# Cross-attention keys: one packed load per stack slot, or separate loads for each unit

## The chip, the cores and the metric

The kernel runs on one core of a Trainium2 chip. The metric is the device time of one execution in microseconds. Engines are TensorE (PE in the profile, its weight loads PEld), VectorE (DVE), ScalarE (ACT), GpSimd (POOL), and SyncE (SP), which here issues every DMA of the kernel.

## The reference

One decoder block in float32: causal self-attention, cross-attention to a short context, and a feed-forward part, each behind a layer norm and with a residual. B = 4 batches, L = 1024 tokens, D = 256, 16 heads of 16, context of 154 tokens, F = 1024.

```python
nx = _ln(x, ln1_scale, ln1_bias)
qkv = nx @ W_qkv
ctx = _attend(q, k, v, causal)
x = x + ctx @ W_self_out
nx = _ln(x, ln2_scale, ln2_bias)
q = _heads(nx @ W_q, B, L)
kv = encoder_output @ W_kv          # 154 rows per batch
ctx = _attend(q, k, v, None)        # softmax over 154 keys
x = x + ctx @ W_cross_out
nx = _ln(x, ln3_scale, ln3_bias)
return x + relu(nx @ W1 + b1) @ W2 + b2
```

## The kernel before

Five stages follow one another, each written out by hand in the program of every engine, with semaphores between them:

- **A** (to about 170 us): layer norm and the q, k, v products of the self-attention, and from the context the keys and values of the cross-attention. Results go to DRAM: q_parts, k_parts, v_aug, and kx_parts, vx_aug for the context.
- **SA**, the causal self-attention (to about 600 us): 16 units (v0 = 0 to 15), four to a batch, each of four heads; 12 steps (`SA.NS`) a unit.
- **C** (about 600 to 684 us): output projection of SA, residual, layer norm, the q product of the cross-attention. It runs over 4 batches and two halves hf of 512 tokens. In each half SP issues, in `sums_c`, a store of the sum (x1_dram, L533) and the loads of the next batch's x and self_ctx (L347, L517, tile vst_mem), and in `products_c` two stores of qx_parts (L554).
- **XA**, the cross-attention (about 684 to 860 us): again 16 units, four to a batch, 4 steps (`XA.NS`) a unit.
- **E** (to the end): output projection, residual, layer norm, feed-forward.

*Stacks.* An operand of the attention is held as a high and a low part (float32r), so that a score matmul has q and k rows stacked over the partitions: 16 rows each of the parts, for two groups j, and two rows for the negated row maximum. There are four slots w = v0 % 4 with a tile q_st[w] and a tile k_st[w], each [128, 2, 1024]. `load_stacks(a, v0, b, sides)` fills one side of a slot by four DMAs: for each j one of 32 partitions (two parts) and one of 16 partitions; all are issued at L417. In SA a slot is filled anew for every unit, for q and k. In XA the keys of a unit are only 154 wide. Before, kx_parts holds the keys of all four batches side by side, 256 columns each (154 of keys, the rest zeros, out of the tile partsx), so that one filling of k_st[w] brings the keys of the units w, w + 4, w + 8 and w + 12; `keys_of` picks the columns. The columns beyond 154 are multiplied in the score matmuls too and must hold finite numbers: POOL sets them to zero in `spare_keys(w)` (L1484) once SA has done with the slot, and SP waits for that (`k_spare`) before it loads.

*Order on SP around the change.* During the last two units of SA: `ahead_c` (store and loads of batch 0 and 1, then the key loads of slots 0 and 1), the last store of self_ctx, and when this has landed the key loads of slots 2 and 3. Then stage C: for b = 0, 1 and both halves `sums_c(b + 1, hf)` and `products_c(b, hf)`; then the q loads of unit 0, and the rest of C with the q loads of units 1, 2 and 3 between. SP issues in program order, one DMA after the other, and a wait holds all behind it.

*Order on TensorE in stage C.* In `dense_c(b)`, for each half: transposes, the projection of the next batch (`project_c`, L818, which waits for vst_mem), two q products (L627). In the last three of the eight halves the row maxima of XA's units 0 and 1 are put between these (`max_tile`, L653; VectorE reduces at L1123). The first of them, at the end of the projection of batch 3's second half, waits in `stack_in[0]` for the q and k loads of unit 0.

Of the kernel before, what the change touches and what calls it, by code (L numbers as in the profile page):

```python
# [12 lines left out]
P = 128  # L13
# [5 lines left out]
def decoder_block_kernel(  # L19
# [33 lines left out]

    kx_parts = dram("kx_parts", (2, NPART, P, 2 * P * B), F32)
# [11 lines left out]
    with ExitStack() as ctx:  # L66
# [63 lines left out]
        with ExitStack() as room:  # L130
# [17 lines left out]
            partsx = sb_room("partsx", [P, KC, NPART, 2 * P], F32R)  # L148
# [61 lines left out]
        class Attention:  # L210
# [9 lines left out]
            def __init__(self, n, causal, nk, nkb, qp, kp_dram, v_dram, out_dram, s_banks, acc, m_banks,  # L220
# [33 lines left out]
                self.stack_in = [sem(f"{n}_stack_in{w}") for w in range(4)]  # L254
                self.v_in = [sem(f"{n}_v_in{c}") for c in range(2)]
# [66 lines left out]
        def keys_of(a, v):  # L322
            width = a.nkb * P
            at = 0 if a.causal else width * (v // 4)
            return k_st[v % 4][:, :, at:at + width]
# [19 lines left out]
        def _(sp):  # L345
# [27 lines left out]
            def store_a(b, more, ahead, then=None):  # L373
# [17 lines left out]
                for c in range(2):  # L391
                    sp.wait_ge(A.lo_ready, 10 + 10 * b + 8 + c + 1)
                    sp.dma_start(one(kx_parts, c).rearrange("u s p t -> p (u s) t")[:, :, 2 * P * b:2 * P * b + 2 * P],
# [8 lines left out]
            sp.wait_ge(ones_ok, 7)  # L402
# [4 lines left out]
            def load_stacks(a, v0, b, sides="qk"):  # L407

                w, u = v0 % 4, v0 // 2 + 2 * b
                for side, st, src in (("q", q_st, a.q_dram), ("k", k_st, a.k_dram)):  # L410
                    for j in range(2):
                        for r, first, count, repeated in RUNS[side] if side in sides else ():
                            rows = one(src, u).rearrange("u s (g j d a) t -> d (u s) g j (a t)", g=2, j=2, d=DK)[:, :, w % 2, j]
                            rows = (rows[:, first:first + 1].to_broadcast([DK, count, 2 * L]) if repeated
                                    else rows[:, first:first + count])
                            p0 = HALF * j + DK * r
                            sp.dma_start(st[w][p0:p0 + DK * count, :, :].bitcast(F32),  # L417
                                         rows.rearrange("d s (i t) -> d s i t", i=2)).then_inc(a.stack_in[w], 16)
# [118 lines left out]
            def ahead_c():  # L537
                for hf in range(2):
                    sums_c(0, hf, True)
                sp.wait_ge(k_spare, 2)  # L540
# [6 lines left out]
            for v in range(2, 4):  # L547
                sp.wait_ge(k_spare, v + 1)
                load_stacks(XA, v, 0, "k")
# [7 lines left out]
            for b in range(B - 2):  # L557
                for hf in range(2):
                    sums_c(b + 1, hf, True)
                    products_c(b, hf)  # L560
            for s in range(4):
                sp.wait_ge(C.parts_stored[s], 16 + 16)
# [53 lines left out]
        def _(pe):  # L616
# [23 lines left out]
            def max_tile(a, v0, b, n, ring):  # L640
# [4 lines left out]
                if n == 0:  # L645
                    pe.wait_ge(a.stack_in[w], 16 * 8 * (v0 // 4 + 1) if a.causal else 16 * 4 * (v0 // 4 + 2))
# [106 lines left out]
            def attention(a, ahead):  # L753
                pe.sem_inc(a.pv_done, PROBS_STEPS)

                def scores(v0, b, s, i):
# [4 lines left out]
                    if s == 0 and i == 0:  # L761
                        pe.wait_ge(a.rows_in[v0 % 2], 4 * 16 * (v0 // 2 + 2 * b + 1))
                    pe.wait_ge(a.exp_done, 4 * (a.NS * v + s) + i + 1)
# [155 lines left out]
        def _(act):  # L919
# [29 lines left out]
            def dense_a(b, more):  # L949
# [20 lines left out]
                for c in range(2):  # L970
                    act.wait_ge(px_stored[c], 16 * b + 16)
                    high(A, 10 * b + 8 + c, partsx[:, c, 0, 0:LX], bank[:, 2 + c, 0:LX])
# [13 lines left out]
            act.wait_ge(ones_ok, 7)  # L986
# [90 lines left out]
        def _(dve):  # L1077
# [6 lines left out]
            dve.memset(partsx[:, :, :, LX:2 * P].rearrange("p c s t -> p (c s) t").bitcast(F32), 0.0).then_inc(ones_ok, 1)  # L1084
# [482 lines left out]
```

## Time and profile before

| | us |
|---|---|
| median of three runs | 1098.93 |
| the three runs | 1099.86, 1089.19, 1098.93 |
| the profiled execution | 1099.86 |
| its span, first to last instruction | 1098.1 |
| TensorE busy | 1008.1 |
| VectorE busy | 784.1 |
| ScalarE busy | 612.4 |
| GpSimd busy | 331.5 |

The profile comes from one execution. Its span is what the shares refer to; the time of the execution has 1.8 us around it. A busy TensorE includes matmuls at either of its two clocks (1.2 and 2.4 GHz); the granted clock is given as a share of the full one, 0.950 in the mean.

### The profile page before, as it was taken

What the parts mean: (1) busy time and instruction counts of PE and PEld (TensorE: products, weight loads), DVE (VectorE), ACT (ScalarE), POOL (GpSimd) and SP (SyncE); (2) the same over time, 40 slices, a digit from 0 to 9 for tenths busy, and PEclk for the clock granted to TensorE, in tenths of its full rate; (3) what the DMA queues carried; (4) which work ended last, traced back from release to release, by engine and by line L of the source; (5) the groups of instructions that cost most, each with busy time, mean ns of one, the idle gap of its engine ahead of it and who ended that gap; (6) DMA issues with size and microseconds to landing.
All of it is one profiled execution on the core that took longest, in us unless ns stands there. A gap on an engine that the chain in (4) does not pass through costs nothing.

```text
span 1098.1 us, 19967 instructions
## 1 busy us (share of the span) xinstructions
PE 1008.1 (92%) x7632; PEld 632.4 (58%) x7632; DVE 784.1 (71%) x1154; ACT 612.4 (56%) x1310; POOL 331.5 (30%) x516
## 2 busy tenths in 40 slices
PE   3968889999999999999999886999998899999997
PEld 3855655555555555555443553444443588888886
DVE  5746677999999999999422575788886855656561
ACT  4623327777777777777654222788887433323221
POOL 8311103323233222322332110011112554545453
PEclk9969999999999999999895997899999899999998
DMA  6885676353535444344015993444542111111100
GB/s 184 295 246 157 188 209 131 60 112 69 112 69 108 68 98 90 70 90 165 21 58 135 286 325 111 94 114 105 123 120 74 50 46 59 58 58 58 39 20 20
DMA packets 78639, 123.47 MB, mean 112 GB/s; under 512 B 11057, under 2 KB 52305, under 8 KB 73553
## 3 DMA queue, kind: packets, MB, share of 16 engines
q1 hardware_dynamic: 78544, 122.21, 43.0%
q8 instruction: 60, 0.98, 0.4%
q14 instruction: 35, 0.28, 0.1%
HBM read 71.96 MB, written 49.17 MB: 110 GB/s over the span
## 4 chain that ended last, share of the span: by engine, by line
PE 78%; DVE 11%; DMA 3%; issue 2%; POOL 2%; ACT 2%; SPq 2%; POOLq 0%; ACTq 0%; DVEq 0%
PE bank L784 18%; PE bank L765 17%; PE bank L653 11%; PE bank L635 8%; DVE mx L1123 8%; PE bank L636 7%; PE bank L637 7%; PE bank L818 2%; PE bank L661 2%; PE bank L627 2%; PE bank L622 1%; ACT probs L1015 1%; DMA vst_mem<-self_ctx 1%; DMA k_st<-k_parts 1%; SPq L417 1%
## 5 line engine op out<-in xcount | busy, mean ns | idle before, releaser
L1015 ACT ACTIVATE probs<-bank 128x512 f32<-128x512 f32 (+3 forms) x1024 | 457.2, 521 | 147.6 <-PE bank L765 141.9
L1123 DVE TENSOR_REDUCE mx<-bank 128x2 f32<-128x1024 f32 (+5 forms) x416 | 435.1, 1084 | 72.9 <-PE bank L653 35.4
L765 PE MATMUL bank<-q_st,k_st 64*128 64x512 f32 (+3 forms) x1024 | 302.3, 439 | 11.7 <-ACT probs L1015 7.5
L765 PEld LDWEIGHTS bank<-q_st,k_st 64*128 64x128 f32 x1024 | 141.9, 189 | 205.2 <-ACT probs L1015 179.6
L653 PE MATMUL bank<-k_st,q_st 62*128 62x154 f32 (+4 forms) x1280 | 229.0, 353 | 31.2 <-DVE mx L1123 20.1
L784 PE MATMUL bank<-probs,nx_mem 128*32 128x512 f32 (+3 forms) x2048 | 239.1, 545 | 0.2
L653 PEld LDWEIGHTS bank<-k_st,q_st 62*128 62x128 f32 x1280 | 145.9, 191 | 77.5 <-DVE mx L1123 58.3
L1454 POOL TENSOR_SCALAR_AFFINE_SELECT probs<-probs 128x256 f32<-128x256 f32 x256 | 103.9, 407 | 226.6 <-ACT probs L1015 226.3
L1533 POOL TENSOR_TENSOR hT_lo<-hT,hT_hi 128x512 fp32r<-128x512 f32 x64 | 93.1, 1475 | 91.9 <-DVE hT_hi L1349 91.9
L1463 POOL TENSOR_TENSOR oN<-oT,rs 128x256 f32<-128x256 f32 x64 | 40.6, 635 | 231.6 <-DVE rs L1207 231.6
L635 PE MATMUL bank<-nxT_lo,hT_hi 128*128 128x256 f32 x256 | 77.6, 303 | 17.7 <-issue 13.7
L936 ACT CAST probs<-bank 128x512 fp32r<-128x512 f32 x48 | 28.2, 587 | 106.1 <-PE bank L627 58.9
L1202 DVE STREAM_TRANSPOSE oT<-bank 128x512 f32<-128x512 f32 x64 | 45.7, 714 | 55.8 <-PE bank L784 55.4
L929 ACT ACTIVATE nxT<-bank,lnb_sb,lns_sb 128x512 f32<-128x512 f32 x48 | 35.0, 778 | 88.5 <-PE bank L622 88.5
L661 PE MATMUL bank<-below,eye 64*128 64x64 bf16 (+1 forms) x1024 | 82.7, 210 | 0.0
L1062 ACT ACTIVATE hT<-bank,b_sb 128x512 f32<-128x512 f32 x64 | 44.2, 690 | 68.8 <-PE bank L637 67.7
L1349 DVE CAST hT_hi<-hT 128x512 fp32r<-128x512 f32 x64 | 60.9, 965 | 26.8 <-ACT hT L1062 26.1
L636 PE MATMUL bank<-nxT_hi,hT_lo 128*128 128x256 f32 x256 | 76.1, 297 | 0.0
L637 PE MATMUL bank<-nxT_hi,hT_hi 128*128 128x256 f32 x256 | 76.0, 297 | 0.0
L784 PEld LDWEIGHTS bank<-probs,nx_mem 128*32 128x32 f32 x2048 | 42.6, 109 | 57.4 <-issue 37.1
L635 PEld LDWEIGHTS bank<-nxT_lo,hT_hi 128*128 128x128 f32 x256 | 53.0, 207 | 19.3 <-issue 19.3
L636 PEld LDWEIGHTS bank<-nxT_hi,hT_lo 128*128 128x128 f32 x256 | 53.2, 208 | 0.0
(119 smaller groups left out, 1260.6 us busy)
## 6 DMA issues: line engine op xcount, KB each, us to landing
xt<-in_x_dram SPq DMA_DIRECT2D x16, 512.0 KB, 5.9
q_parts<-probs SPq DMA_DIRECT2D x16, 512.0 KB, 6.7
k_parts<-probs SPq DMA_DIRECT2D x16, 512.0 KB, 4.0
q_st<-q_parts SPq DMA_DIRECT2D x32, 256.0 KB, 4.8
k_st<-k_parts SPq DMA_DIRECT2D x32, 256.0 KB, 6.6
qx_parts<-probs SPq DMA_DIRECT2D x16, 512.0 KB, 7.4
q_st<-qx_parts SPq DMA_DIRECT2D x32, 256.0 KB, 4.7
v_aug<-vst_mem SPq DMA_DIRECT2D x8, 544.0 KB, 4.4
```

The lines of the kernel that those rows point to most:

```text
L635: pe.matmul(dst, a_hi, b_lo, start=(j == 0), stop=False)
L636: pe.matmul(dst, a_lo, b_hi, start=False, stop=False)
L637: last = pe.matmul(dst, a_hi, b_hi, start=False, stop=(j == len(terms) - 1))
L653: last = pe.matmul(banks[:, j, keys * y:keys * y + keys], q_st[w][h0:h0 + KROWS, i, P * qb:P * qb + P], keys_of(a, v0)[h0:h0 + KROWS, i, k ...
L661: last = pe.matmul(banks[:, j, end - width:end], eye[h0:h0 + HALF, e0:e0 + P], below[h0:h0 + HALF, 0:width], start=False, stop=width == HALF)
L765: pe.matmul(bank[:, m, 0:n], keys_of(a, v0)[rows, i // 2, P * kb:P * kb + P], q_st[w][rows, i // 2, lo:lo + n], start=True, stop=True).the ...
L784: last = pe.matmul(bank[32 * i:32 * i + 32, a.acc[hf % a.AB], lo - HF * hf:lo - HF * hf + n], v_cur[w // 2][:, col:col + 32], probs[:, pt, ...
L1015: act.activation(probs[:, use % NPT, 0:n], bank[:, a.s_banks[use % a.SB], 0:n], ACT.Exp, scale=SCALE).then_inc(a.exp_done, 1)
L1123: dve.tensor_reduce(mx[:, par, part].rearrange("p (j y) -> p j y", j=2)[:, :, blocks.start:blocks[-1] + 1:blocks.step], banks[:, :, 0:len( ...
L1349: dve.tensor_copy(hT_hi[:, f, :], hT[:, f % HRING, :]).then_inc(h_hi, 1)
L1454: pool.affine_select(out=tri, in_=tri, compare_op=ALU.is_ge, fill=0.0, base=0, pattern=[[0, 2], [1, P]], channel_multiplier=-1).then_inc(a ...
L1533: pool.tensor_tensor(hT_lo[:, f, :], hT[:, f % HRING, :], hT_hi[:, f, :].bitcast(F32), ALU.subtract).then_inc(h_lo, 1)
```

## The change

kx_parts becomes one block per batch and pair of heads, 154 columns wide, without padding; partsx shrinks with it, and its memset and the waits for that memset go. Each XA unit gets key loads of its own: for each j two of 32 partitions x 154 columns (one for each i, as the DMA does not take both in one) and one of 16 partitions x 2 x 154, so six a unit and 96 in all, against 16 before. Those of units 0 to 3 stand where the packed ones stood. Those of units 4 to 15 are put into stage C, three units (18 DMAs) behind `products_c` of each of the first four halves, and count on a semaphore `keys_in`, for which TensorE waits ahead of unit 4. In k_st[w] the keys of a unit now lie in 512 columns in one piece. SP waits for SA's scores and no longer for POOL; POOL's zeroing moves behind SA, and TensorE waits for it ahead of XA's first score.

```diff
--- before.py
+++ after.py
@@ -50,8 +50,7 @@
     k_parts = dram("k_parts", (2 * B, NPART, P, L), F32)
     v_aug = dram("v_aug", (B, L, H * NV), F32)
     qx_parts = dram("qx_parts", (2 * B, NPART, P, L), F32)
-
-    kx_parts = dram("kx_parts", (2, NPART, P, 2 * P * B), F32)
+    kx_parts = dram("kx_parts", (2 * B, NPART, P, LX), F32)
     vx_aug = dram("vx_aug", (B, LX, H * NV), F32)
     self_ctx = dram("self_ctx", (2 * B, P, L), F32)
...
@@ -145,7 +144,7 @@
             cx = sb_room("cx", [KPX, 2, D])
             cxT = sb_room("cxT", [P, KC, LX])
             cxT_hi, cxT_lo = sb_room("cxT_hi", [P, KC, LX], F32R), sb_room("cxT_lo", [P, KC, LX], F32R)
-            partsx = sb_room("partsx", [P, KC, NPART, 2 * P], F32R)
+            partsx = sb_room("partsx", [P, KC, NPART, LX], F32R)
             vstx = sb_room("vstx", [KPX, 2, H, NV])
 
...
@@ -252,6 +251,8 @@
                 self.diag = [s for s in range(self.NS) if causal and P * self.steps[s][1] >= HF * self.steps[s][0]]
                 self.ND = 2 * len(self.diag)
                 self.stack_in = [sem(f"{n}_stack_in{w}") for w in range(4)]
+                if not causal:
+                    self.keys_in = sem(f"{n}_keys_in")
                 self.v_in = [sem(f"{n}_v_in{c}") for c in range(2)]
                 self.m_ready = sem(f"{n}_m_ready")
...
@@ -320,9 +321,9 @@
 
 
         def keys_of(a, v):
-            width = a.nkb * P
+            width = 2 * a.nkb * P
             at = 0 if a.causal else width * (v // 4)
-            return k_st[v % 4][:, :, at:at + width]
+            return k_st[v % 4][:, :, :].rearrange("p i t -> p (i t)")[:, at:at + width].rearrange("p (i t) -> p i t", i=2)
 
         def unit_banks(a, use, ring):
...
@@ -390,7 +391,7 @@
                     load_ctx(b + 1)
                 for c in range(2):
                     sp.wait_ge(A.lo_ready, 10 + 10 * b + 8 + c + 1)
-                    sp.dma_start(one(kx_parts, c).rearrange("u s p t -> p (u s) t")[:, :, 2 * P * b:2 * P * b + 2 * P],
+                    sp.dma_start(one(kx_parts, 2 * b + c).rearrange("u s p t -> p (u s) t"),
                                  partsx[:, c].bitcast(F32)).then_inc(px_stored[c], 16)
                 sp.wait_ge(v_evac, 2 + 5 * b + 5)
...
@@ -399,7 +400,6 @@
             for hf in range(2):
                 sp.wait_ge(A.nx_ready, hf + 1)
                 load_x(A, x, 1, hf)
-            sp.wait_ge(ones_ok, 7)
             for b in range(B - 3):
                 store_a(b, True, True)
 
@@ -407,15 +407,21 @@
             def load_stacks(a, v0, b, sides="qk"):
 
                 w, u = v0 % 4, v0 // 2 + 2 * b
-                for side, st, src in (("q", q_st, a.q_dram), ("k", k_st, a.k_dram)):
+                for side, st, src, n in (("q", q_st, a.q_dram, L), ("k", k_st, a.k_dram, a.nk)):
                     for j in range(2):
                         for r, first, count, repeated in RUNS[side] if side in sides else ():
                             rows = one(src, u).rearrange("u s (g j d a) t -> d (u s) g j (a t)", g=2, j=2, d=DK)[:, :, w % 2, j]
-                            rows = (rows[:, first:first + 1].to_broadcast([DK, count, 2 * L]) if repeated
+                            rows = (rows[:, first:first + 1].to_broadcast([DK, count, 2 * n]) if repeated
                                     else rows[:, first:first + count])
                             p0 = HALF * j + DK * r
-                            sp.dma_start(st[w][p0:p0 + DK * count, :, :].bitcast(F32),
-                                         rows.rearrange("d s (i t) -> d s i t", i=2)).then_inc(a.stack_in[w], 16)
+                            into = a.stack_in[w] if a.causal or side == "q" or v0 < 4 else a.keys_in
+                            if side == "k" and not a.causal and count > 1:
+                                for i in range(2):
+                                    sp.dma_start(keys_of(a, v0)[p0:p0 + DK * count, i, 0:n].bitcast(F32),
+                                                 rows[:, :, n * i:n * i + n]).then_inc(into, 16)
+                            else:
+                                sp.dma_start((st[w] if side == "q" else keys_of(a, v0))[p0:p0 + DK * count, :, 0:n].bitcast(F32),
+                                             rows.rearrange("d s (i t) -> d s i t", i=2)).then_inc(into, 16)
 
             def load_values(a, v0, b):
                 c = v0 % 4 // 2
@@ -537,7 +543,7 @@
             def ahead_c():
                 for hf in range(2):
                     sums_c(0, hf, True)
-                sp.wait_ge(k_spare, 2)
+                sp.wait_ge(SA.st_ready, 4 * SA.NS * (4 * B - 2))
                 for v in range(2):
                     load_stacks(XA, v, 0, "k")
...
@@ -545,7 +551,6 @@
 
 
             for v in range(2, 4):
-                sp.wait_ge(k_spare, v + 1)
                 load_stacks(XA, v, 0, "k")
 
             def products_c(b, hf):
@@ -558,6 +563,8 @@
                 for hf in range(2):
                     sums_c(b + 1, hf, True)
                     products_c(b, hf)
+                    for v in range(3):
+                        load_stacks(XA, 4 + 6 * b + 3 * hf + v, 0, "k")
             for s in range(4):
                 sp.wait_ge(C.parts_stored[s], 16 + 16)
...
@@ -643,7 +650,12 @@
                 blocks, k0, keys, _ = a.tiles[n]
                 use, banks = a.tile_use(v, n), unit_banks(a, a.tile_use(v0, n), ring)
                 if n == 0:
-                    pe.wait_ge(a.stack_in[w], 16 * 8 * (v0 // 4 + 1) if a.causal else 16 * 4 * (v0 // 4 + 2))
+                    if a.causal:
+                        pe.wait_ge(a.stack_in[w], 16 * 8 * (v0 // 4 + 1))
+                    else:
+                        pe.wait_ge(a.stack_in[w], 16 * 6 + 16 * 4 * (v0 // 4 + 1))
+                    if not a.causal and v0 == 4:
+                        pe.wait_ge(a.keys_in, 16 * 6 * (4 * B - 4))
                 if v0 or n >= ring:
                     pe.wait_ge(a.m_free, use - ring + 1)
                 for y, (i, qb) in enumerate(divmod(x, 8) for x in blocks):
@@ -760,6 +772,8 @@
                     m = a.s_banks[(4 * (a.NS * v0 + s) + i) % a.SB]
                     if s == 0 and i == 0:
                         pe.wait_ge(a.rows_in[v0 % 2], 4 * 16 * (v0 // 2 + 2 * b + 1))
+                        if not a.causal and v0 == 0:
+                            pe.wait_ge(k_spare, 4)
                     pe.wait_ge(a.exp_done, 4 * (a.NS * v + s) + i + 1)
                     rows = slice(HALF * (i % 2), HALF * (i % 2) + HALF)
...
@@ -969,7 +983,7 @@
                     values_a(b, hf, 1)
                 for c in range(2):
                     act.wait_ge(px_stored[c], 16 * b + 16)
-                    high(A, 10 * b + 8 + c, partsx[:, c, 0, 0:LX], bank[:, 2 + c, 0:LX])
+                    high(A, 10 * b + 8 + c, partsx[:, c, 0, :], bank[:, 2 + c, 0:LX])
                 act.wait_ge(vx_stored, 16 * b + 16)
                 act.wait_ge(v_ready, 5 * b + 5)
                 for kb in range(2):
@@ -983,7 +997,7 @@
             for k in range(KC):
                 act.copy(wv_hi[:, k, :], wqkv_sb[:, k, 2 * D:3 * D]).then_inc(w_high_a, 1)
             act.wait_ge(w_in, 16 * 8)
-            act.wait_ge(ones_ok, 7)
+            act.wait_ge(ones_ok, 6)
             scaled(A, 0, 0, 0, 0)
             for k in range(KC):
...
@@ -1081,7 +1095,6 @@
             dve.memset(vstx[:, :, :, DK:NV].rearrange("p k h e -> p (k h) e"), 1.0).then_inc(ones_ok, 1)
             dve.memset(mx[:, :, :, :].rearrange("p a b c -> p (a b c)"), LOWEST).then_inc(ones_ok, 1)
             dve.memset(nx_mem[:, 2 * VCOLS - 32 + NV:2 * VCOLS], 0.0).then_inc(ones_ok, 1)
-            dve.memset(partsx[:, :, :, LX:2 * P].rearrange("p c s t -> p (c s) t").bitcast(F32), 0.0).then_inc(ones_ok, 1)
 
             for ph, k in ((A, 10), (C, 2)):
...
@@ -1179,7 +1192,7 @@
                     for j in range(2):
                         between(hf, 10 + j)
                 for c in range(2):
-                    low(A, 10 * b + 8 + c, partsx[:, c, :, 0:LX], bank[:, 2 + c, 0:LX])
+                    low(A, 10 * b + 8 + c, partsx[:, c], bank[:, 2 + c, 0:LX])
 
             moments_a(0, 0)
...
@@ -1477,25 +1490,21 @@
                 sequence(pool, a, slot)
 
 
-
-            def spare_keys(w):
+            def ahead_c(step):
+
+                if step in (2, 6):
+                    pool.wait_ge(w_late, 16 * 4)
+                    order_heads(pool.tensor_copy, wqx_sb, wq_sb, step // 4, w_ordered)
+                if step in (11, 19):
+                    deviation(C, step // 16, step // 16)
+
+            attention(SA, ahead_c)
+
+
+            for w in range(4):
                 pool.wait_ge(SA.st_ready, 4 * SA.NS * (4 * B - 3 + w))
                 spare = k_st[w][:, :, :].rearrange("p i t -> p (i t)").rearrange("p (x t) -> p x t", t=2 * P)[:, :, LX:2 * P]
                 pool.memset(spare.bitcast(F32), 0.0).then_inc(k_spare, 1)
-
-            def ahead_c(step):
-
-                if step in (2, 6):
-                    pool.wait_ge(w_late, 16 * 4)
-                    order_heads(pool.tensor_copy, wqx_sb, wq_sb, step // 4, w_ordered)
-                if step in (7, 8, 15):
-                    spare_keys({7: 0, 8: 1, 15: 2}[step])
-                if step in (11, 19):
-                    deviation(C, step // 16, step // 16)
-
-            attention(SA, ahead_c)
-
-            spare_keys(3)
 
             def dense_c(b, more):
                 for hf in range(2):
```

## Rows read from the trace of the kernel before

**Rows 1.** The page: TensorE's busy time, and the DMA share in 40 slices.
```profile
PE 1008.1 (92%) x7632; PEld 632.4 (58%) x7632; DVE 784.1 (71%) x1154; ACT 612.4 (56%) x1310; POOL 331.5 (30%) x516
...
DMA  6885676353535444344015993444542111111100
```

**Rows 2.** The page: engines of the chain of work that ended last.
```profile
PE 78%; DVE 11%; DMA 3%; issue 2%; POOL 2%; ACT 2%; SPq 2%; POOLq 0%; ACTq 0%; DVEq 0%
```

**Rows 3.** Windows of stage C: busy us of PE, PEld, DVE, ACT, POOL, clock, DMA share, GB/s.
```profile
609.00:621.00 12.00, 8.01 (x34) 5.40 (x33) 7.01 (x21) 3.15 (x5) 1.21 (x2) 1.00 1.01 289
...
621.00:629.00 8.00, 8.00 (x23) 5.20 (x22) 3.73 (x11) 0.59 (x1) 0.52 (x2) 0.79 1.04 366
...
648.85:684.05 35.20, 24.34 (x112) 12.94 (x113) 20.38 (x35) 6.40 (x10) 1.56 (x4) 0.81 0.50 159
```

**Rows 4.** The chain from 603 us on, in order of time: start us, us, what.
```profile
603.55 0.54 SPq L417
...
607.76 0.58 SPq L417
...
608.39 0.42 SPq L533
...
609.41 10.78 DMA vst_mem<-self_ctx
```

**Rows 5.** Timeline of SP's queue: start us, us, line, operation, tiles, count.
```profile
584.50 17.29 SPq L479 DMA_DIRECT2D self_ctx<-oC  x2
...
610.32 1.15 SPq L554 DMA_DIRECT2D qx_parts<-probs  x2
...
626.39 0.36 SPq L533 DMA_DIRECT2D x_dram<-xn  x1
...
634.15 0.36 SPq L533 DMA_DIRECT2D x_dram<-xn  x1
...
638.79 3.70 SPq L417 DMA_DIRECT2D q_st<-qx_parts  x4
```

**Rows 6.** Timeline of the engines around stage C, with idle time before in brackets.
```profile
606.94 0.20 POOL L1395 TENSOR_TENSOR veps<-mv,eps_sb 128x4 f32<-128x4 f32 x1 [5.54 <-DVE mv L1103]
...
620.23 5.41 PE L818 MATMUL bank<-wso_sb,vst_mem 128*128 128x256 f32 x16 [3.99 <-DMA vst_mem<-self_ctx]
...
629.78 3.62 PE L818 MATMUL bank<-wso_sb,vst_mem 128*128 128x256 f32 x16
...
648.85 0.56 PE L653 MATMUL bank<-k_st,q_st 62*128 62x154 f32 x6
...
651.52 1.09 DVE L1123 TENSOR_REDUCE mx<-bank 128x6 f32<-128x924 f32 x1
...
684.05 0.66 PE L765 MATMUL bank<-q_st,k_st 64*128 64x512 f32 x3
```

**Rows 7.** Single lines of the kernel: ns of one, least/median/most, and first and last start.
```profile
L417 SPq DMA_DIRECT2D k_st<-kx_parts x16: 542/574/582, 579.3 to 607.8; - x16
...
L429 SPq DMA_DIRECT2D nx_mem<-vx_aug x16: 408/566/855, 683.6 to 814.6; - x16
...
L396 SPq DMA_DIRECT2D vx_aug<-vstx x4: 322/323/592, 46.2 to 166.4; - x4
...
L554 SPq DMA_DIRECT2D qx_parts<-probs x16: 359/370/2325, 610.3 to 683.2; - x16
...
L1484 POOL MEMSET k_st<- x4: 778/779/782, 543.3 to 600.6; 128x816 f32 x4
```

**Rows 8.** DMA issues: engine, count, KB each, median us from issue to landing.
```profile
k_st<-kx_parts SPq DMA_DIRECT2D x8, 256.0 KB, 7.1
...
q_st<-qx_parts SPq DMA_DIRECT2D x32, 128.0 KB, 4.8
```

**Rows 9.** SP's waits, first and last of 24 lines: us in total, times, longest.
```profile
SPq L417 <- PE bank L765: 185.7, 24, 18.8
...
SPq L66 <- PEq L66: 0.2, 1, 0.2
```

More of the change, by code:

```diff
@@ L1477, in attention @@
                 sequence(pool, a, slot)
-            def spare_keys(w):
-                pool.wait_ge(SA.st_ready, 4 * SA.NS * (4 * B - 3 + w))
-                spare = k_st[w][:, :, :].rearrange("p i t -> p (i t)").rearrange("p (x t) -> p x t", t=2 * P)[:, :, LX:2 * P]
-                pool.memset(spare.bitcast(F32), 0.0).then_inc(k_spare, 1)
             def ahead_c(step):
@@ L1496, in _ @@
             attention(SA, ahead_c)
-            spare_keys(3)
+            for w in range(4):
+                pool.wait_ge(SA.st_ready, 4 * SA.NS * (4 * B - 3 + w))
+                spare = k_st[w][:, :, :].rearrange("p i t -> p (i t)").rearrange("p (x t) -> p x t", t=2 * P)[:, :, LX:2 * P]
+                pool.memset(spare.bitcast(F32), 0.0).then_inc(k_spare, 1)
             def dense_c(b, more):
```

## The prediction

> **What bounds the kernel now.** I read the page's busy shares first [rows 1], then its slices over time, then the chain of work that ended last, and last the queue of SP beside TensorE in the one stage that the change touches.
>
> TensorE is busy 92% of the span and carries 78% of the chain that ended last [rows 1, 2]. So a change of loads can only matter where TensorE stops for one. In the slices the DMA engines are full in the 23rd and 24th (604 to 659 us) [rows 1]. That is stage C, the dense work between the two attentions. Its windows show it sharper: from 609 to 629 us the DMA share is about 1.0 at 289 to 366 GB/s, and TensorE has a gap in 609 to 621 [rows 3]. The chain in this stretch says who caused the gap. Eight key loads of L417 are issued back to back from 603.55 to 608.34, then the loads of the next batch, whose self_ctx takes 10.78 us to land [rows 4]; TensorE starts again at 620.23, after a gap of 4.0 us [rows 6].
>
> The reader should note in rows 4 what a load costs SP, quite apart from its transfer: 0.54 to 0.58 us of issue and a little to the next (608.39 - 603.55 = 4.84 us for eight), 0.60 us a piece. SP is one queue in program order. What stands behind these issues waits.
>
> **The change part by part.**
>
> *Fewer key bytes, more key issues.* Before, one slot w of k_st gets the keys of all four batches at once: 4 loads, 16 in all [rows 7], of 32 or 16 partitions x 8 KB, so 256 or 128 KB [rows 8]. After, each of the 16 units has its own 6 loads of 154 columns: 96 loads. One moves 32 x 154 x 4 = 19.7 KB. Bytes fall from 3.0 MB to 1.9 MB; issues rise by 80. They fall in three places:
> (a) units 0 and 1, at 579.3 [rows 7]: 12 issues in place of 8, 4 x 0.60 = 2.4 us more of SP. Behind them stands the store of self_ctx, two issues that with their wait last from 584.50 to 601.79 [rows 5], so there are some 15 us of cover. Cost 0.
> (b) units 2 and 3, at 603.55: 12 in place of 8, so 2.4 us later: SP is at sums_c(1, 0) at 610.75 and not at 608.39.
> (c) units 4 to 15: 18 new issues in each of four halves of stage C, 18 x 0.60 = 10.8 us a half, 43.2 us in all, on a queue that must also issue the next x, the next self_ctx and the two qx_parts stores of the half.
>
> *Does SP have room for (c)?* A half of stage C takes TensorE 7.76 us (626.39 to 634.15 between two stores of x1) [rows 5]. The same half needs 1.9 us for x1, x and self_ctx (608.39 [rows 4] to 610.32 [rows 5]) and 0.8 us for two stores at 0.36 to 0.37 us and gaps [rows 7], so 2.7 us without waits. With the keys it is 2.7 + 10.8 = 13.5 us: SP, not TensorE, sets the pace of four halves.
>
> *The price of an issue of the new form.* The trace has no load of 32 x 616 bytes. Nearest is L417 itself: its loads of 128 KB and 256 KB all cost 542 to 582 ns [rows 7], so size hardly enters. Small loads confirm that: nx_mem<-vx_aug, of 128 or 26 partitions x 544 bytes, has a median of 566 and a least of 408 ns. Stores from SBUF are cheaper, 322 ns at the least for vx_aug [rows 7], and that is the far end of what the rows allow. I take 0.56 + 0.04 = 0.60, by the row of the same line; the bounds are 0.44 (408 ns and the gap; 0.36 by the store) and, where the queue is filled and the issue held back as for q_st at 638.79 (3.70 us for four [rows 5], 0.92 each), some 0.70 on average.
>
> *The sum.* 603.55 + 12 x 0.60 = 610.75; loads of batch 2 to 612.65, stores to 613.45, 18 keys to 624.25. Three more halves of 13.5 us: 664.75. Then the four q loads of unit 0, the last one issued at 666.55; the 128 KB form lands 4.8 us after issue [rows 8]: 671.35. TensorE needs these for the first maximum tile of the second attention, which ran at 648.85 before [rows 6]. From there the work is the same as before and in the same order, 35.2 us to the first score matmul at 684.05. Shift: 671.35 - 648.85 = **22.5 us**. SP never waits for TensorE meanwhile: the last load that TensorE waits for before that tile, self_ctx of batch 3, second half, is issued at 651.25 + 1.9 = 653.15, lands by about 659 and leaves over 8 us for the projection (3.6 us [rows 6]) and the sums behind it.
>
> Off this come 1.9 us: the tile was done at 649.41, but VectorE, which still had the moments of batch 3 to work out, reduced it only at 651.52 [rows 6]; now they are long done. On top comes the clock. TensorE stands idle for some microseconds ahead of 671.35; the granted clock in such patchy stretches is 0.79 to 0.81 [rows 3], and a projection of sixteen matmuls took 5.41 us at 620.23, where the clock was 0.79, against 3.62 at 629.78 [rows 6]: once that much extra, 1.8 us. The two cancel. The gap of 4.0 us at 616 shrinks (batch 2 is issued 2.4 us later, but without 1.5 MB of keys in front of it), and gains nothing, since SP sets the pace from here on. **+22.4 us.**
>
> *Zeroing of the spare columns.* Four POOL memsets of 0.78 us [rows 7] leave the end of the first attention and run after it, 600.6 to 604; POOL is next needed at 606.94 [rows 6]. SP no longer waits for them, but none of the 24 lines of its waits names POOL [rows 9]: gain 0. TensorE's new wait on them stands at the first score, 80 us later: 0. Without that cover it would be 3.1 us.
> *Keys_in.* TensorE waits once, before unit 4, for all 72 late loads, which land by 667 at the latest; unit 4 comes two units after the start of the second attention: 0.
> *Memset of partsx, its wait, the smaller kx_parts stores*: one memset of 128x408 on VectorE at the start, while x is still on its way (one of twice the size takes 0.78 us on POOL [rows 7]), and eight stores of 154 in place of 256 columns, behind TensorE-bound work: 0, at most 0.5 us of gain.
>
> The profiled execution took 1099.86 us (span 1098.1), 0.9 above the median 1098.93. 1098.9 + 22 = **1121 us**.
>
> **The rivals.**
> 1. *Issues of small loads are cheap.* At the least load row, 0.44 us: 603.55 + 5.3 + 2.7 + 7.9 = 619.45, three halves of 10.6 to 651.25, q loads issued by 653.1, landed 657.9; shift 9.1 - 1.9 = 7 us, with next to no stall and so no loss by the clock: 1106. For: the least of 408 ns. Against: sixteen loads of this very line within 542 to 582 ns.
> 2. *Only bytes count: faster.* The place is the gap before 620.23. If an issue cost less than any store does, SP would fit into 7.76 us a half (2.7 + 18 x 0.28 = 7.7: 0.28 us an issue is the point from which it decides), the 1.5 MB of keys would no longer stand in front of batch 2, and the 4.0 us would go: 1095. For: a DMA share of 1.0 around it. Against: even a small store, vx_aug, takes 0.32 us [rows 7]. The Trainium skill's page "DMA: Bandwidth & Descriptors" (section Issuing engines are not separate DMA queues) holds that the sequencer's time to start a DMA is usually small beside the DMA itself, which speaks for this rival; rows 4 and 5 disagree for short loads, and the sum above goes by them.
> 3. *It costs more.* Eighteen loads in a row fill the queue (0.70 us an issue: 84 x 0.10 = 8 us more) or the clock stays at half through the 35.2 us after the stall (two more products, 4 us): 1129 to 1133.
> 4. *The new loads change nothing* because SP has the room: from 608.39 to 638.79, the first q load [rows 4, 5], there are 30.4 us; four halves need 4 x 2.7 = 10.8 of them, and 43.2 do not fit in the other 19.6. I give it nothing of its own; a smaller form of it is rival 1.
>
> **How the numbers follow.** Forecast 0.68, rival 1 and prices between it and the forecast 0.16, rival 3 0.12, rival 2 0.04. The range goes from rival 1's 1106, just above it, to rival 3: 1107 to 1131. About 1% (11 us) is what a measurement here can tell from no change. Slower by over 1% needs an issue price over about 0.47 us ((22.4 - 11) / 84 = 0.14 below 0.60): 0.85; within 1%: 0.11; faster: 0.04.
>
> **What would show it.** In the profile after, SP's queue should show four groups of 18 L417 loads of 10.8 us each and no idle time from 603 to 667; the q loads of unit 0 some 26 us later; stores of x1 13.5 us apart; a DMA share in stage C well under 1; TensorE waiting for vst_mem in several halves and once, longest, for q_st at its first maximum tile; the second attention and stage E of the same length as before, moved by about 22 us. An issue below 0.45 us, or waits of SP for VectorE within stage C, would prove the forecast wrong; so would a first stage or an attention whose length changes by more than 2 us.

## The result and the profile after

| | us |
|---|---|
| before, first comparison | 1095.75 median of 4 runs (1089.19 to 1099.86) |
| changed, first comparison | 1125.92 median of 4 runs (1124.92 to 1131.17), ratio 1.029, 95% interval 1.022 to 1.036 |
| changed, timed again | 1127.64 median of 6 runs beside 1090.31, ratio 1.030, interval 1.024 to 1.035 |
| changed, profiled execution | 1128.81, span 1127.1 |

The changed kernel is slower by 3%: about 32 us by the ratio, 30 by the medians of the first comparison. Ratios and intervals, here and below, leave out the executions that fell into a slower state of the chip, and the medians do not. The page's own view of engines hardly shows it: TensorE's busy time rose by 2.4 us only, its share of the span fell from 92% [rows 1] to 90%.

```profile
PE 1010.5 (90%) x7632; PEld 636.5 (56%) x7632; DVE 785.5 (70%) x1153; ACT 612.3 (54%) x1310; POOL 331.6 (29%) x516
...
DMA  6884575344545434353224666454553111111100
```

The DMA slices show where to look. The two full slices of before [rows 1] are gone; in their place stand slices of 4 to 6 tenths that last longer. Stage C is next cut out by windows: from the first projection of batch 1 (600.52 before, 594.79 after) to the first score of the second attention (684.05 and 712.86). Columns are start and end, length, busy us of PE, PEld, DVE, ACT, POOL, then clock, DMA share and GB/s. The kernel before:

```profile
0.00:166.70 166.70, 127.55 (x786) 96.25 (x786) 107.94 (x193) 62.39 (x149) 48.26 (x77) 0.94 0.70 213
...
600.50:684.05 83.55, 68.70 (x289) 43.99 (x289) 51.54 (x121) 19.98 (x32) 8.48 (x16) 0.90 0.76 233
684.05:1098.00 413.95, 383.48 (x2637) 277.04 (x2635) 276.22 (x414) 206.47 (x361) 142.34 (x120) 0.95 0.27 70
```

And the changed kernel, with the first of the windows of [rows 3]:

```profile
0.00:169.70 169.70, 128.35 (x786) 96.54 (x786) 107.66 (x192) 62.39 (x149) 48.29 (x77) 0.93 0.70 206
...
594.80:712.86 118.06, 79.44 (x289) 50.07 (x289) 53.60 (x122) 20.20 (x32) 11.09 (x19) 0.80 0.57 166
712.86:1127.00 414.14, 384.15 (x2637) 276.85 (x2635) 275.97 (x414) 206.56 (x361) 142.36 (x120) 0.95 0.27 70
...
609.00:621.00 12.00, 7.04 (x27) 5.54 (x26) 3.11 (x7) 1.93 (x3) 1.15 (x2) 0.72 0.78 230
```

Stage C grew from 83.5 to 118.1 us, by 34.5. Everything behind it takes the same 414 us to 0.2. TensorE has the same 289 matmuls in the stage and 39 us without work in place of 15, at a clock of 0.80 in place of 0.90; the DMA share is down from 0.76 to 0.57. So no engine that does work is the limit, and what is left to look at is the queue that hands out the work. SP's timeline, one half of stage C with what stands before it, and the q loads behind the fourth:

```profile
598.65 1.19 SPq L420 DMA_DIRECT2D k_st<-kx_parts  x2
...
604.32 2.52 SPq L420 DMA_DIRECT2D k_st<-kx_parts  x2
...
607.52 0.58 SPq L539 DMA_DIRECT2D x_dram<-xn  x1
608.15 0.51 SPq L348 DMA_DIRECT2D xt<-in_x_dram  x1
608.70 1.06 SPq L523 DMA_DIRECT2D vst_mem<-self_ctx  x1
609.80 1.07 SPq L559 DMA_DIRECT2D qx_parts<-probs  x2
610.91 1.73 SPq L420 DMA_DIRECT2D k_st<-kx_parts  x2
612.69 0.61 SPq L423 DMA_DIRECT2D k_st<-kx_parts  x1
...
622.25 0.59 SPq L423 DMA_DIRECT2D k_st<-kx_parts  x1
622.89 0.58 SPq L539 DMA_DIRECT2D x_dram<-xn  x1
...
638.40 0.58 SPq L539 DMA_DIRECT2D x_dram<-xn  x1
...
653.80 0.58 SPq L539 DMA_DIRECT2D x_dram<-xn  x1
...
669.41 2.37 SPq L423 DMA_DIRECT2D q_st<-qx_parts  x4
```

Key issues run from 610.91 to 622.84 without a pause, then the next half's three transfers go out. The stores of x1 are 15.4 us apart (15.37, 15.51, 15.40); before they were 7.76 [rows 5]. TensorE's timeline shows what it waits for at each of the four halves, and then for the q loads of unit 0; the number in brackets is the idle time ahead:

```profile
615.45 5.65 PE L832 MATMUL bank<-wso_sb,vst_mem 128*128 128x256 f32 x16 [4.96 <-DMA vst_mem<-self_ctx]
...
630.82 6.48 PE L832 MATMUL bank<-wso_sb,vst_mem 128*128 128x256 f32 x16 [5.42 <-DMA vst_mem<-self_ctx]
...
646.32 5.41 PE L832 MATMUL bank<-wso_sb,vst_mem 128*128 128x256 f32 x16 [4.71 <-DMA vst_mem<-self_ctx]
...
662.13 6.19 PE L832 MATMUL bank<-wso_sb,vst_mem 128*128 128x256 f32 x16 [6.10 <-DMA vst_mem<-self_ctx]
...
676.30 0.93 PE L665 MATMUL bank<-k_st,q_st 62*128 62x154 f32 x6 [7.98 <-DMA q_st<-qx_parts]
```

Those waits are put down to a DMA. The transfer is not what is late: the chain has the first of these loads landing 6.70 us after its issue at 608.70, quicker than the 10.78 us of [rows 4]. It was issued late. The chain of work that ended last, in the changed kernel between 590 and 740 us, gives 14.4 and 7.4% of that stretch to the issues of L420 and L423 (L423 issues the q loads too).

### The profile page after: what moved, and what is told of

The parts are those of the page before. It is cut to its first block, busy times and chain, and to the rows that moved or that the text cites. A ratio compares the mean times of both kernels' runs of the same rounds, so it can differ in the third digit from the quotient of the medians.

```text
span 1127.1 us, 20045 instructions
## 1 busy us (share of the span) xinstructions
PE 1010.5 (90%) x7632; PEld 636.5 (56%) x7632; DVE 785.5 (70%) x1153; ACT 612.3 (54%) x1310; POOL 331.6 (29%) x516
## 4 chain that ended last, share of the span: by engine, by line
PE 73%; DVE 11%; SPq 5%; DMA 5%; issue 3%; POOL 2%; ACT 1%; POOLq 0%; DVEq 0%; ACTq 0%
PE bank L798 17%; PE bank L779 16%; PE bank L665 10%; PE bank L642 8%; DVE mx L1136 7%; PE bank L643 7%; PE bank L644 7%; PE bank L673 2%; PE bank L634 2%; SPq L420 2%; SPq L423 2%; PE bank L832 2%; DMA q_st<-nm 1%; DMA vst_mem<-self_ctx 1%; DVE nx_mem L1122 1%
## 5 line engine op out<-in xcount | busy, mean ns | idle before, releaser
L779 PE MATMUL bank<-q_st,k_st 64*128 64x512 f32 (+3 forms) x1024 | 299.3, 434 | 11.2 <-ACT probs L1029 7.7
L665 PE MATMUL bank<-k_st,q_st 62*128 62x154 f32 (+4 forms) x1280 | 231.4, 356 | 39.7 <-DVE mx L1136 18.0
L798 PE MATMUL bank<-probs,nx_mem 128*32 128x512 f32 (+3 forms) x2048 | 233.6, 534 | 0.5 <-POOL probs L1467 0.5
L832 PE MATMUL bank<-wso_sb,vst_mem 128*128 128x256 f32 x128 | 38.9, 468 | 21.2 <-DMA vst_mem<-self_ctx 21.2
```

Source lines behind the costliest of these rows:

```text
L665: last = pe.matmul(banks[:, j, keys * y:keys * y + keys], q_st[w][h0:h0 + KROWS, i, P * qb:P * qb + P], keys_of(a, v0)[h0:h0 + KROWS, i, k ...
L779: pe.matmul(bank[:, m, 0:n], keys_of(a, v0)[rows, i // 2, P * kb:P * kb + P], q_st[w][rows, i // 2, lo:lo + n], start=True, stop=True).the ...
L798: last = pe.matmul(bank[32 * i:32 * i + 32, a.acc[hf % a.AB], lo - HF * hf:lo - HF * hf + n], v_cur[w // 2][:, col:col + 32], probs[:, pt, ...
L832: last = pe.matmul(bank[:, 4 + i, D * (t % 2):D * (t % 2) + D], cT[:, hf, k, P * t:P * t + P], wso_sb[:, k, :], start=(k == 0), stop=(k == ...
```

## The experiments

Theory Q: SP's queue is what costs. An issue takes 0.635 us whatever it moves, and a half of stage C takes the longer of 7.76 us and 3.4 us + 0.635 us for each added load. Both numbers are read from the changed kernel's profile: 607.52 to 610.91 for the five other transfers, and the step from one key issue to the next. Against it stand three rivals: the other parts of the change (M), each load costing its share in whatever way (L), and the transfers themselves (D). Stage C below is the time from the first projection of batch 1 to the first score of the second attention, read from each profile; it is free of what varies before it, but not of what varies within it (below).

**No late keys.**
```diff
                     products_c(b, hf)
-                    for v in range(3):
-                        load_stacks(XA, 4 + 6 * b + 3 * hf + v, 0, "k")
```
(and TensorE's wait for them gone)


> The changed kernel without the 72 key loads of units 4 to 15 in stage C and without TensorE's wait for them; those units score against what is left in k_st, so this part of the output is not the reference's, and all the work stays. Theory Q (SP's queue: an issue costs 0.635 us, and a half of stage C takes the longer of 7.76 us and 3.4 us + 0.635 us an added load): 30 us off the changed kernel, 1094 to 1098 us, level with the kernel before. Rival M (the other parts: TensorE's waits, the zeroing moved, the 24 small loads of units 0 to 3) keeps part of the loss: 1105 us or more.


Measured: 1091.72 us median of 10 runs, beside 1088.99 for the kernel before; ratio 1.001, interval 0.997 to 1.005. The time lies below the expected 1094 to 1098 us, as the kernel before did too in this series; level with that kernel it is. To within the interval, some 5 us, the 72 loads are the whole loss. The other edits, with POOL's zeroing at its new place, TensorE's wait for it and the 24 loads of units 0 to 3, cost nothing that the timing resolves.

Stage C is 86.6 us, 3.1 above 83.5. Of these, 0.8 lie ahead of the first projection of batch 2, where TensorE waited 4.77 us in place of 3.99: 12 key loads still stand in front of the loads of that batch. Another 2.1 lie between the first maximum tile and the first score. That stretch took 35.2 us in the kernel before, 37.3 here, 34.2 in the next run and 37.2 in the last but one, which has the packed loads, at granted clocks of 0.81, 0.77, 0.80 and 0.77. So it varies by 3 us without following the loads, and its 2.1 us can't be put down to them. Rival M falls.

**One and two units a half.**
```diff
-                    for v in range(3):
+                    for v in range(1):
```
(`range(2)` in the second; TensorE waits for 24 or 48 loads in place of 72)


> As the last, but with the loads of one unit (6) behind each of the four halves, 24 in place of 72; the other units' keys are left out of the computation. Theory Q: 3.4 + 6 x 0.635 = 7.2 us fits into a half of 7.76, so nearly free: 0 to 4 us above the kernel without them. Rival L (each load costs its share, through the DMA engines or otherwise): 24/72 of 30 us, so 10 us above.

> Two units (12 loads) behind each of the four halves, 48 in all; the other units' keys are left out. Theory Q: a half is 3.4 + 7.6 = 11.0 us, 3.3 above 7.76, four times: 13 to 16 us above the kernel without late loads, SP's queue without a pause. Rival L: 20 us above.


Measured with one unit: 1095.25 us, ratio to before 1.0035 (0.999 to 1.008), stage C 83.6 us. With two: 1109.28 us, ratio 1.014 (1.006 to 1.022), stage C 101.8 us; that is 17.6 us above the kernel without late loads by the medians (only four runs here), a little over the 13 to 16 expected. The first four stores of x1 on SP's queue with one unit a half, and with two:

```profile
609.23 0.58 SPq L539 DMA_DIRECT2D x_dram<-xn  x1
...
616.81 0.58 SPq L539 DMA_DIRECT2D x_dram<-xn  x1
...
624.81 0.58 SPq L539 DMA_DIRECT2D x_dram<-xn  x1
...
632.73 0.58 SPq L539 DMA_DIRECT2D x_dram<-xn  x1
```

```profile
611.38 0.58 SPq L539 DMA_DIRECT2D x_dram<-xn  x1
...
623.30 0.58 SPq L539 DMA_DIRECT2D x_dram<-xn  x1
...
634.83 0.58 SPq L539 DMA_DIRECT2D x_dram<-xn  x1
...
646.35 0.59 SPq L539 DMA_DIRECT2D x_dram<-xn  x1
```

The half is 7.6 to 8.0 us with 6 loads and 11.5 to 11.9 us with 12; with 18 it was 15.4. From 0 to 6 loads the time moves by 3.5 us in the medians, which the spread of the runs covers, and stage C does not grow (83.6 after 86.6; with one profile each, 3 us is the grain of this reading); from 6 to 12 stage C grows by 18.2 us and from 12 to 18 by 16.3. Counted only to the first maximum tile, which leaves out the stretch that varies, the stage takes 49.3, 49.4, 66.2 and 81.5 us with 0, 6, 12 and 18 loads a half: steps of 0.1, 16.8 and 15.3. This is the knee of a queue that had room for 6 issues a half and not for 12; by the theory the knee lies at (7.76 - 3.4) / 0.635 = 6.9. A cost by share would have given three equal steps of 10 us: rival L falls. The theory's 3.4 + 12 x 0.635 = 11.0 us is short by 0.5 to 0.9, for a reason that comes below.

**The same issues, a tenth of the bytes.**
```diff
+                            m = 16 if side == "k" and not a.causal and v0 >= 4 else n
...
-                                sp.dma_start(keys_of(a, v0)[p0:p0 + DK * count, i, 0:n].bitcast(F32),
-                                             rows[:, :, n * i:n * i + n]).then_inc(into, 16)
+                                sp.dma_start(keys_of(a, v0)[p0:p0 + DK * count, i, 0:m].bitcast(F32),
+                                             rows[:, :, n * i:n * i + m]).then_inc(into, 16)
```
(and the load of 16 partitions likewise)


> All 72 late loads in their places, but of 16 columns each instead of 154, a tenth of the bytes; the other columns are not loaded, so the output is not the reference's. Theory Q: the issue costs the same whatever is moved, so level with the changed kernel, 1122 to 1127 us, L420 and L423 still at 0.59 us. Rival D (the transfers of many short rows hold up the other loads): most of the 30 us back, about 1100 us.


Measured: 1129.38 us median of 4 runs, a little above the expected 1122 to 1127, and they lie far apart (1113.63 to 1133.04); ratio to before 1.026, interval 1.013 to 1.039. The profiled run is the fastest of them: its stage C begins at 587.09, against 594.79 in the changed kernel's profile, and takes 117.3 us, as with the full loads. The issues of single loads (least, median, most in ns), a tenth of the size for 48 of these 64 and 24 of these 32:

```profile
L421 SPq DMA_DIRECT2D k_st<-kx_parts x64: 554/592/1248, 574.4 to 659.6; - x64
...
L424 SPq DMA_DIRECT2D k_st<-kx_parts x32: 571/592/997, 575.7 to 660.2; - x32
```

The medians with full loads are 592 too. The loads became nearly empty and nothing was won. Rival D falls.

**Another queue.** The 72 loads are issued by ScalarE, nine behind the scaling of each of the eight halves; no work is left out.
```diff
                     scaled(C, 1, n, hf, 6)
+                    for i in range(9 * n, 9 * n + 9):
+                        late_keys(act, i)
```
(SP's late loads gone; ahead of its first issue ScalarE waits for the last scores of the self-attention)


> All 72 late loads stay in stage C with their full bytes, but ScalarE issues them on its own queue, nine behind the layer norm's scaling of each of the eight halves; SP keeps the rest. Nothing is left out of the computation. Theory Q: what costs is SP's program order, so most of the 30 us comes back: ScalarE is busy 2.8 of 7.76 us a half and nine issues take some 5.4 us, just over its gap, so 0 to 1 us a half are lost: 1092 to 1102 us. Rival D (the transfers themselves, or any 72 loads in this stage): stays at about 1120 us or more.


Measured: 1093.61 us median of 12 runs beside 1087.97; ratio 1.0045, interval 1.001 to 1.008. Stage C is 87.1 us. Same loads, same stage, same bytes, and 31 of its 34.5 us are back. Stage C is within 0.5 us of the kernel without any late load (86.6), and its stretch from the first tile to the first score is as long (37.3 in both), so the 3.6 us above 83.5 are in the main not ScalarE's. Its queue now carries the loads at 0.61 to 0.62 us each, in its own order. Its timeline in the second half:

```profile
597.68 0.66 ACTq L351 DMA_DIRECT2D k_st<-kx_parts  x1
598.36 0.61 ACTq L354 DMA_DIRECT2D k_st<-kx_parts  x1
599.01 1.80 ACTq L351 DMA_DIRECT2D k_st<-kx_parts  x2
...
603.29 0.62 ACTq L354 DMA_DIRECT2D k_st<-kx_parts  x1
...
604.01 1.07 ACT L963 CAST probs<-bank 128x512 fp32r<-128x512 f32 x2 [5.81 <-PE bank L647]
```

The two casts of this half come out together at 604.01, right behind the last issue (603.29 + 0.62 us). So the issues fill ScalarE's gap to its end, and a little past it, as reckoned. TensorE's pace does not suffer: its projections of the second half of batch 2 and of batch 3 begin at 619.28, 627.05 and 634.81, 7.8 us apart as in the kernel before.

**The same issues at other places of the same queue.**
```diff
             def ahead_c():
-                for hf in range(2):
-                    sums_c(0, hf, True)
+                sp.wait_ge(SA.st_ready, 4 * SA.NS * (4 * B - 3))
+                for v in (0, 4, 8):
+                    load_stacks(XA, v, 0, "k")
+                sums_c(0, 0, True)
                 sp.wait_ge(SA.st_ready, 4 * SA.NS * (4 * B - 2))
-                for v in range(2):
+                for v in (12, 1, 5, 9, 13):
                     load_stacks(XA, v, 0, "k")
+                sums_c(0, 1, True)
+                sp.wait_ge(SA.st_ready, 4 * SA.NS * (4 * B - 1))
+                for v in (2, 6):
+                    load_stacks(XA, v, 0, "k")
...
-                    for v in range(3):
-                        load_stacks(XA, 4 + 6 * b + 3 * hf + v, 0, "k")
...
+            for v in (3, 10):
+                load_stacks(XA, v, 0, "k")
             products_c(B - 1, 0)
             rows(XA, 0, 0)
+            for v in (14, 7):
+                load_stacks(XA, v, 0, "k")
```
(each wait is for the scores that free the slots; 11 and 15 stand in windows 1 and 2 of the second attention, and TensorE waits for the last four units on a semaphore of their own)


> The changed kernel with the same 96 key loads, all on SP, but put where SP waits anyway: units 0, 4, 8, 12, 1, 5, 9, 13, 2 and 6 in the last two units of the self-attention, 3 and 10 behind the q loads of unit 2, 14 and 7 behind the first rows, 11 and 15 in windows 1 and 2 of the cross-attention; nothing is left out. Stage C then has no key load ahead of batch 3's. Theory Q: an issue costs nothing while SP would wait: 30 us back, and the first loads of stage C go out up to 5 us sooner than in the kernel before: 1082 to 1092 us. Rival L: each of 96 issues costs wherever it stands: above 1105 us.


Measured: 1082.26 us median of 12 runs; ratio to before 0.996, interval 0.993 to 0.999. Stage C is 79.6 us. All 96 loads are on SP, and the kernel is 0.1 to 0.7% faster than the one before. SP's queue in the stage:

```profile
593.99 0.37 SPq L544 DMA_DIRECT2D x_dram<-xn  x1
...
599.86 0.36 SPq L544 DMA_DIRECT2D x_dram<-xn  x1
...
607.63 0.36 SPq L544 DMA_DIRECT2D x_dram<-xn  x1
...
615.39 0.36 SPq L544 DMA_DIRECT2D x_dram<-xn  x1
```

The halves are at 7.8 us again, and the x1 store of the second half is the only one that follows its predecessor sooner, at 5.9. TensorE waits for no vst_mem.

**The packed loads, moved only.**
```diff
-            for v in range(2, 4):
-                sp.wait_ge(k_spare, v + 1)
-                load_stacks(XA, v, 0, "k")
...
                 load_stacks(XA, 1 + hf, 0, "q")
+            for v in range(2, 4):
+                sp.wait_ge(k_spare, v + 1)
+                load_stacks(XA, v, 0, "k")
```


> The kernel before, with one thing moved: the packed key loads of slots 2 and 3 (8 loads, 1.5 MB) from ahead of stage C to behind the q loads of unit 2, where SP and the DMA engines have room. Nothing is left out. Theory Q: the first loads of batch 2 go out at 605 and not at 608.4 us and have no keys in front of them, so the gap of 4 us goes: 3 to 6 us faster than before. Rival P (stage C is bound by TensorE and by a full DMA share anyway): within 1 us of before.


Measured: 1084.24 us median of 12 runs; ratio 0.998, interval 0.995 to 1.001. Stage C is 79.6 us against 83.5. The profile shows the step: no wait for vst_mem, and the eight loads at 638.60, where SP used to wait:

```profile
638.60 4.79 SPq L417 DMA_DIRECT2D k_st<-kx_parts  x8
```

The time is 2 us less by the ratio, where 3 to 6 were expected, and the interval takes in zero; so a gain of 3.9 us is seen in stage C of one profile and not shown in the total. Within the stage, 6.0 us are won up to the first maximum tile (42.4 against 48.3: the gap of 4.0 us, and the projection behind it at 3.62 in place of 5.41), and 2.0 are lost between it and the first score, where the granted clock was 0.77 in place of 0.81.

This kernel with its packed loads and the one with 96 small loads spread over SP have the same stage C, 79.6 us. So what the latter gained on the kernel before belongs to the place of the key loads, no longer in front of the loads of batch 2, and not to their form.

**The changed kernel once more.**


> The changed kernel once more, unaltered, timed beside the kernel before in more rounds: the first comparison rests on four runs of each and leaves the size between 24 and 39 us. Stage C grew by some 34 us between the two profiles; theory Q, by which nothing outside stage C changed, expects 32 to 36 us in the time as well. Rival O (something outside stage C gives some back or costs more): a difference under 28 or over 40 us.


Measured: 1127.64 us, ratio 1.030, interval 1.024 to 1.035, that is 26 to 38 us, 32 in the middle (37 by the medians); stage C 118.6 us. It agrees with the 34.5 us of the stage and with the 32 to 36 expected, and leaves no room for a large effect elsewhere.

## Why the prediction was right, and what it got too small

*What bounds stage C after the change.* Right. SP sets the pace of the four halves, TensorE waits once a half for vst_mem and longest for q_st at its first maximum tile, the DMA share falls and the later stages keep their length. The rival "only bytes count" did not come to pass, and nearly empty loads cost the same. A late key load is issued in 0.59 us and lands after 2.4. By the rule on the sequencer's time (the Trainium skill, "DMA: Bandwidth & Descriptors", section Issuing engines are not separate DMA queues) the issue is usually small beside the transfer. The trace agrees, with 2.4 us to land against 0.59 us of issue, and yet the kernel lost 3%: key loads that take 2.4 us to land were issued every 0.635 us, so landings overlap and the issues of one queue do not. The prediction said that rows 4 and 5 disagree with this rule for short loads. They do not: the loads there are large ones, and 0.54 to 0.58 us of issue stand beside 7.1 us to land [rows 4, 8]. What told against the rival of free issues was their number, not the ratio of one issue to one transfer.

The row of the DMA issues in the changed kernel (count, KB each, median us from issue to landing):

```profile
k_st<-kx_parts SPq DMA_DIRECT2D x96, 19.2 KB, 2.4
```

*The size.* 22 us were forecast, 30 to 32 measured. That is the difference of the rival that costs more (1129 to 1133, so 30 to 34 above its base of 1098.9), and its price of 0.70 us an issue was the nearer one: the 84 issues took (8.87 + 4 x 12.0) / 84 = 0.68 us each. The missing part can be read off. Stage C grew by 34.5 us and not 22.4:

| step of the sum | forecast | measured | more |
|---|---|---|---|
| 12 keys of units 2 and 3 | 7.2 | 8.87 (598.65 to 607.52) | 1.7 |
| four halves of 18 keys and 5 transfers | 54.0 | 61.9 (607.52 to 669.41) | 7.9 |
| q loads to the first tile | 6.6 | 6.9 (to 676.30) | 0.3 |
| first tile to first score | 35.1 | 36.6 (to 712.86) | 1.5 |
| first projection to first key issue | 3.0 | 3.9 | 0.8 |

The step that failed is the price of an issue and of a half. The new loads take 592 ns in the median and 0.635 from one to the next, 0.60 had been taken from loads at 574; and each half has three things that the sum did not: the store of x1 takes 0.58 us behind key loads and 0.36 without them, the two stores of qx_parts take 1.07 together in place of 0.8, and the first loads behind the big transfers are held back (1.73 us for two at 610.91; 2.52 for two at 604.32, among the keys of units 2 and 3). That makes 3.4 us for the five transfers, against 2.7, and 12.0 for the keys, against 10.8. The forecast knew this hold-up from q_st at 638.79 [rows 5] and put it into a rival instead of the sum. The repetition makes it big: 84 issues and four halves multiply every 0.01 us.

*The two corrections that were to cancel.* The clock's cost came (the first product behind the wait took 3.78 us against 1.98 before, and the clock from tile to score was 0.75 against 0.81 [rows 3]). The gain of 1.9 us from moments done in advance did not: TensorE's next tile stands behind that product in its order, so it was the slow product and no longer VectorE that set it. Together 1.5 us instead of 0. But this stretch took from 34.2 to 37.3 us in the other kernels, also without any stall ahead of it, so the 1.5 is no more than its spread.

*The gap ahead of the loads of batch 2.* It was said to shrink; it was 4.96 us against 4.0, as the issue came later by more than the landing got quicker. It did not matter for the sum, for the reason given there.

*Parts costed at nothing.* Zeroing, its new wait and partsx: confirmed together, to some 5 us, by the kernel without late keys, not one by one. The wait for the late keys' own semaphore is not in that kernel; it is in those that issue the 72 loads on ScalarE or spread them on SP, and does not hold them up visibly either. The zeroing alone was not tried.

*The signs that were to prove it wrong.* Two of them showed, and neither carries the loss. In stage C SP did wait for VectorE, twice at the stores of qx_parts, 0.8 us in all. And two stages changed their length by more than 2 us: the first score came at 169.7 us and not at 166.7, and from there to stage C it took 425.1 us and not 433.8. That sign was set too sharply for what executions vary by: over the ten profiles, of both kernels and their variants, the first lies between 164.6 and 169.7 and the second between 421 and 434, and the changed kernel profiled again had 169.4 and 431.1. The stores of x1 were to be 13.5 us apart and were 15.4, by the sizes above.

*The base.* The sum was made against a profiled execution of 1099.86 us; the kernel before later ran at medians of 1088 to 1096, 4 to 12 us below. The difference was mis-sized by 8 to 10 us and the time by 5 only, because the base fell. So the forecast of 1121 came closer to 1125.92 than its working deserves, and that part is luck.

## What to carry to other kernels

Count the issues that a change adds to a queue, and compare them with the idle time of that queue in the one stage where they go, not with the bytes or with the span: up to the knee they are free (6 a half here), past it each costs its full 0.6 us, and everything queued behind it comes late. Look for another place in the queue before you look for another queue: the same 96 loads cost 32 us with 72 of them in stage C, and nothing where SP waited anyway. When a trace puts a wait down to a DMA, see first whether it was long in landing or late in being issued.

## What the runs showed of the hardware

Where nothing holds it back, the issue of a load on SP costs 0.59 us for 2 KB as for 19 KB, and 0.54 to 0.58 for 128 or 256 KB; on ScalarE's queue it costs 0.61 to 0.62. Behind the big transfers of a half the first two key issues took 1.73 us, and 1.75 in the kernel with nearly empty key loads (at 618.04), so that hold-up does not come from the bytes of the keys. A store that follows small loads costs more than the same store otherwise (0.58 against 0.36 us); no run here says why. Nor does a run try a load of 32 partitions that brings both halves i at once, so the reason given above for two loads in its place is not shown.

The kernel before varied from 1081 to 1100 us over 29 runs in one series. A part that may belong to this can be seen in the profiles. In the last two units of the self-attention, which the change hardly touches, the granted clock differs between executions of like code. The window of 540 to 586 us in the kernel before, in the changed kernel, and in the changed kernel profiled again:

```profile
540.00:586.00 46.00, 43.21 (x213) 17.27 (x212) 10.87 (x31) 27.30 (x63) 13.66 (x30) 0.79 0.29 83
```

```profile
540.00:586.00 46.00, 42.27 (x260) 18.62 (x259) 11.46 (x32) 30.89 (x75) 15.07 (x38) 1.00 0.25 79
```

```profile
540.00:586.00 46.00, 43.48 (x223) 20.02 (x223) 9.37 (x24) 25.94 (x64) 13.26 (x34) 0.81 0.13 43
```

The clock has two levels, 1.2 and 2.4 GHz, and 0.79 is a mixture of them. At 1.00 TensorE gets through 260 matmuls, at 0.79 through 213 and at 0.81 through 223. Stage C begins at 594.79 us in the profile with 1.00, and at 600.52 and 600.45 in the other two. The profiles with 1.00 and 0.81 are of the same kernel, so that is some 6 us between two executions with nothing changed, and a reason to compare a stage from its own start and not from that of the span.
